# Gated expert layers: all 39 gathers issued in one row with a place each, then the 39 scatters

## The chip, the cores and the metric

One core of one Trainium2 chip runs the whole program. The metric is the device time of one execution in microseconds (us), the median of several. The core has a matrix engine (TensorE, PE), VectorE (DVE), ScalarE (ACT), GpSimd (POOL) and SyncE (SP), and 16 DMA engines that move data between HBM and on-chip memory (SBUF). POOL and SP issue the transfers of this kernel; the page calls POOL's queue q0 (software_dynamic) and SP's q1 (hardware_dynamic).

## The reference

`x` is 8 x 256 tokens of 128 numbers. Six layers follow each other:

```python
x = x + 0.5 * glu(layernorm(x))     # 8 experts, the best 2 of each token
x = x + attention(layernorm(x))
x = x + 0.5 * glu(layernorm(x))     # same weights as above
x = x + 0.5 * mlp(layernorm(x))     # 8 experts, the best 2, plus a shared part
x = x + rwkv(layernorm(x))
x = x + 0.5 * mlp(layernorm(x))
```

In `glu` an expert is `(x @ W0 + b0) * silu(x @ W1 + b1) @ W2 + b2` with 128 inputs and 512 hidden numbers. In `mlp` it is `gelu(x @ W1 + b1) @ W2 + b2`. Everything is float32.

## The kernel before, in words

Each engine has its own program, written out by hand, and semaphores join them. An expert layer (lines 325 to 896) is built by the same functions for both kinds: `m.gated` is true for the two `glu` layers ("gated") and false for the two `mlp` layers ("plain"). It has these steps:

- The tokens are normalised, and their rows go to the HBM tensor `xn_rows`. The router picks two experts for each of the 2,048 tokens, so there are 4,096 assignments. They are sorted by expert into tiles of 128 rows. Each expert's rows begin at a new tile, so up to `NTILE` = 39 tiles are needed, and the program always works through 39.
- DVE builds two tables. `sidx` says where each tile row's result belongs, `gidx` which token it reads. They come from a table that is 0 where a tile row is padding: lines 814 and 815 make of it `sidx` = 4096 and `gidx` = 4096 & 2047 = 0. So every padding row reads token row 0, and its result is dropped by the scatter's bounds check (line 389).
- POOL issues per tile one **gather** (line 380: 128 rows of 512 bytes from `xn_rows` into `xg`) and one **scatter** (line 387: the tile's result `yo` to `y_rows` in HBM). The scatter of tile j waits until DVE has written `yo` of tile j (`_yo`).
- SP issues per tile the weights of its expert (`tile_weights`, line 325): 772.5 KB in a gated layer, 514.5 KB in a plain one. The ring `wt` has 5 places in gated layers and 7 in plain ones, so the load for tile j waits until tile j - 5 (or j - 7) has been through (`_ysb`).
- PE works per gated tile through 1 transpose of `xg` (`tile_in`, line 596), 8 matmuls up (lines 605 and 607), 4 down (line 615) and 1 transpose out (line 622). ACT and DVE form the hidden values between them. In a plain tile there are 4 up (line 661) and 4 down (line 669), with the transposes at lines 650 and 676.
- When all scatters have landed (`_scattered`), SP loads `y_rows` back, and DVE adds them to `x_tok` (line 867).

The two kinds differ in the order of POOL's work, in `moe_pool` (line 404). A plain layer issues all gathers and then all scatters, and `xg` has a place for each tile. A gated layer uses 6 places of `xg` in turn (`xg_place`): the gather of tile j waits until PE has transposed tile j - 6 (`_gT`), and from tile 9 on the gathers and scatters take turns, with the scatter of tile j - 3 behind the gather of tile j + 6. `xg` is 39 places long in either case (line 227). Its semaphores `_xg_in0` to `_xg_in5` are six in both kinds.

The profile's line numbers are those of the file before. The layers are called by their order: first gated layer (about 0 to 176 us of the span), attention, second gated layer (385 to 557 us), first plain layer (557 to 724 us), rwkv, second plain layer (834 to 1000 us).

Of the kernel before, what the change touches and what calls it, by code (L numbers as in the profile page):

```python
# [23 lines left out]
NTILE = (2 * NT * P + E * (TS - 1)) // TS  # L24
NA = -(-NTILE // 2) * 2
SLOTS_BASE = 2 * NT * P
WSLOTS, XSLOTS, PIECES, LAG = 5, 6, 4, 3
BEHIND = 3


PLACES, PLAG, OUT, HIDS = 7, 7, 4, 12
# [90 lines left out]
def build_program(nc, x_in, glu_pack, glu_gate, glu_gate_b, mlp_pack, mlp_gate, mlp_shared, mlp_rows,  # L122
                  attn_pack, rwkv_pack, rwkv_cols, out, stages=("glu", "attn", "glu", "mlp", "rwkv", "mlp")):
    ctx = ExitStack()
    with ctx:
        def sb(name, shape, dt=F32):
            return ctx.enter_context(nc.sbuf_tensor(name, shape, dt))
# [3 lines left out]
        def sem(name):  # L131
            if name not in sems:
                sems[name] = ctx.enter_context(nc.semaphore(name))
            return sems[name]
# [3 lines left out]
        ident = sb("ident", [P, P])  # L138
# [14 lines left out]
        xn_dram = nc.dram_tensor("xn_rows", [NT * P, D], F32)  # L153
# [7 lines left out]
        XT, YO = banks[6][:, 0:TS], banks[7][:, 0:TS]  # L161
# [58 lines left out]
        def shared_place(*tensors):  # L220
            with ExitStack() as place:
                return [place.enter_context(nc.sbuf_tensor(n, s, d)) for n, s, d in tensors]

        xm_tok, xT_sb, wt, eq_a, oh_a, oh_b, xg, xt, act_ring, hid, yt, yo, y_in, sh_tok, mix_w, cv_w = shared_place(
            ("xm_tok", [P, NT, D], F32), ("xT_sb", [P, NBLK, BC], F32), ("weights", [P, WSLOTS, GLU_COLS], F32),
            ("eq_a", [P, 2 * NT, NA], F32), ("oh_a", [P, 2 * NT, NA], R32), ("oh_b", [P, 2 * NT, P], R32),
            ("xg", [P, NTILE, D], F32), ("xt", [P, 4, TS], F32), ("act_ring", [P, 4, TS], F32),
            ("hid", [P, HIDS, TS], F32), ("yt", [P, 3, TS], F32), ("yo", [P, NTILE, D], F32),
            ("y_in", [P, 2, NT, D], F32), ("sh_tok", [P, NT, D], F32),
            ("mix_w", [P, 2, 1024], F32), ("cv_w", [P, 512], F32))  # L230
# [52 lines left out]
        def rstd_pool(pool, st, name, n, slot=0):  # L283
            pool.wait_ge(sem(st + name + "_var"), st.at(name + "_var", n + 1))
            pool.tensor_tensor(rstd[:, slot, :], var_eps[:, slot, :], neghalf[:, :], ALU.pow).then_inc(  # L285
                sem(st + name + "_rstd"), 1)
# [33 lines left out]
        def weight(m, j, first, count):  # L320

            at = (j % m.places) * m.cols + first
            return wt_flat[:, at:at + count]
# [43 lines left out]
                        sem(st + f"_y_in{k}{b}"), 16)  # L367


        def xg_place(m, j):  # L370

            return j if not m.gated else j % XSLOTS

        def gather(pool, n, st, m, j):
            slot = j % XSLOTS
            if j >= XSLOTS and not m.gated:
                pool.wait_ge(sem(st + f"_xg_in{slot}"), st.at(f"_xg_in{slot}", 16 * (j // XSLOTS)))
            elif j >= XSLOTS:
                pool.wait_ge(sem(st + "_gT"), st.at("_gT", j - XSLOTS + 1))
            pool.indirect_dma_start(  # L380
                out=xg[:, xg_place(m, j), :], out_offset=None, in_=xn_dram.ap()[:, :],
                in_offset=bass.IndirectOffsetOnAxis(ap=gidx[:, j:j + 1], axis=0)).then_inc(
                sem(st + f"_xg_in{slot}"), 16)

        def scatter(pool, n, st, m, j):
            pool.wait_ge(sem(st + "_yo"), st.at("_yo", j + 1))
            pool.indirect_dma_start(  # L387
                out=y_dram.ap()[0:2 * NT * P, :], out_offset=bass.IndirectOffsetOnAxis(ap=sidx[:, j:j + 1], axis=0),
                in_=yo[:, j, :], in_offset=None, bounds_check=SLOTS_BASE - 1, oob_is_err=False).then_inc(
                sem(st + "_scattered"), 16)  # L390
# [13 lines left out]
        def moe_pool(pool, n, st, m):  # L404
            for b in range(NBLK):
                pool.wait_ge(sem(st + "_in_var"), st.at("_in_var", b + 1))
                pool.tensor_tensor(scale_in[:, b, :], var_eps[:, b % 2, :], neghalf[:, :], ALU.pow).then_inc(
                    sem(st + "_in_rstd"), 1)
            pool.wait_ge(sem(st + "_xn_out"), st.at("_xn_out", 16 * NBLK))
            pool.wait_ge(sem(st + "_idx"), st.at("_idx", 1))  # L410
            if not m.gated:
                for j in range(NTILE):
                    gather(pool, n, st, m, j)
                for j in range(NTILE):
                    scatter(pool, n, st, m, j)
                for b in range(NBLK):
                    rstd_pool(pool, st, "_out", b, b % 2)
                return
            for j in range(XSLOTS):
                gather(pool, n, st, m, j)  # L420
            for j in range(NTILE):
                if j + XSLOTS < NTILE:
                    gather(pool, n, st, m, j + XSLOTS)
                if j >= BEHIND:
                    scatter(pool, n, st, m, j - BEHIND)
            for j in range(NTILE - BEHIND, NTILE):
                scatter(pool, n, st, m, j)


        def moe_act(act, n, st, m):  # L430
# [159 lines left out]
        def gated_tiles_pe(pe, n, st, m):  # L590
            def tile_in(j):
                slot = j % XSLOTS
                pe.wait_ge(sem(st + f"_xg_in{slot}"), st.at(f"_xg_in{slot}", 16 * (j // XSLOTS + 1)))
                if j:
                    pe.wait_ge(sem(st + "_xt"), st.at("_xt", j))
                nc.tensor.transpose(XT, xg[:, slot, :], ident[:, :]).then_inc(sem(st + "_gT"), 1)

            def up(j, c):
                k, slot = HC * j + c, j % m.places
                if c == 0:  # L600
                    pe.wait_ge(sem(st + "_xt"), st.at("_xt", j + 1))
                    pe.wait_ge(sem(st + f"_w_in{slot}"), st.at(f"_w_in{slot}", 16 * (j // m.places + 1)))
                if k >= 4:
                    pe.wait_ge(sem(st + "_hid"), st.at("_hid", k - 3))
                nc.tensor.matmul(banks[k % 4][:, TS:2 * TS], weight(m, j, c * P, P), xt[:, j % 2, :],  # L605
                                 start=True, stop=True)
                nc.tensor.matmul(banks[k % 4][:, 0:TS], weight(m, j, 512 + c * P, P), xt[:, j % 2, :],  # L607
                                 start=True, stop=True).then_inc(sem(st + "_up"), 1)

            def down(k):  # L610
                j, c = k // HC, k % HC
                pe.wait_ge(sem(st + "_hid"), st.at("_hid", k + 1))
                if c == 0 and j >= 2:
                    pe.wait_ge(sem(st + "_ysb"), st.at("_ysb", j - 1))
                nc.tensor.matmul(YD[j % 2], weight(m, j, 1024 + c * P, P), hid[:, k % 4, :],  # L615
                                 start=c == 0, stop=c == HC - 1).then_inc(sem(st + "_dn"), 1)

            def tile_out(j):
                pe.wait_ge(sem(st + "_ysb"), st.at("_ysb", j + 1))
                if j:  # L620
                    pe.wait_ge(sem(st + "_yo"), st.at("_yo", j))
                nc.tensor.transpose(YO, yt[:, j % 2, :], ident[:, :]).then_inc(sem(st + "_yT"), 1)

            tile_in(0)
            for j in range(NTILE):
                for c in range(HC):
                    up(j, c)
                    k = HC * j + c - LAG
                    if k >= 0:
                        down(k)  # L630
                    if c == 0 and j >= 2:
                        tile_out(j - 2)
                    if c == 1 and j + 1 < NTILE:
                        tile_in(j + 1)
            tile_out(NTILE - 2)
            for k in range(HC * NTILE - LAG, HC * NTILE):
                down(k)
            tile_out(NTILE - 1)
# [930 lines left out]
        def rwkv_dve(v, n, st, m):  # L1569
# [96 lines left out]
            if not prepared(n):  # L1666
                for i in range(11):
# [43 lines left out]
        parts = {"rwkv": (None, rwkv_sp, rwkv_pool, rwkv_act, rwkv_pe, rwkv_dve),  # L1711
                 "attn": (None, attn_sp, attn_pool, attn_act, attn_pe, attn_dve),
                 "glu": (GLU, moe_sp, moe_pool, moe_act, moe_pe, moe_dve),
                 "mlp": (MLP, moe_sp, moe_pool, moe_act, moe_pe, moe_dve)}

        @block.sync
# [122 lines left out]
```

## Time and profile before

| | |
|---|---|
| median of 3 runs | 1008.08 us (1003.9 to 1009.2) |
| the profiled execution | 1001.86 us, of it 1000.1 us between first and last instruction |
| PE busy | 766.3 us (77%) |
| DVE busy | 528.4 us (53%) |
| ACT busy | 471.1 us (47%) |
| POOL busy | 422.0 us (42%) |
| 156 gathers on POOL | 150.4 us, 964 ns each |
| 156 scatters on POOL | 155.4 us, 996 ns each |
| DMA | 153.78 MB, 154 GB/s over the span |

How to read it. "Busy" is the time that an engine spends in instructions. In the lists of instructions, square brackets give how long the engine had been idle before one and what ended that idle time ("issue": nothing that the profile shows). PEclk is the clock granted to PE, with 1.00 for full speed. "DMA share" is the mean busy share of the 16 DMA engines, and GB/s what they moved. MB are millions of bytes; a KB of the issue rows is 1,024 bytes. One profiled execution stands behind all rows, so sums are made against its own 1001.86 us.

### The profile page before, as it was taken

The page shows a single profiled execution, that of the slowest core. Times are in us where ns is not written, and L with a number is a line of the kernel's source. Part 1 is how long each engine was busy: PE and PEld are TensorE (multiplying, and loading weights), DVE is VectorE, ACT ScalarE, POOL GpSimd, SP SyncE. Part 2 cuts the span into 40 slices and gives each one's busy share as a digit, 9 for nine tenths or more (in the row PEclk, how much of TensorE's full clock was granted, in tenths as well). Part 3 has the DMA queues.
Part 4 walks back from the last instruction along what each step waited for, and adds up shares of the span by engine and source line. Part 5 has one row for each costly group of instructions (what it writes and reads, how often), then busy time and mean ns, then how long its engine had stood idle before and what let it go on. Part 6 is the DMA issues. An engine that isn't in the chain of part 4 may idle for free.

```text
span 1000.1 us, 17434 instructions
## 1 busy us (share of the span) xinstructions
PE 766.3 (77%) x5348; PEld 679.3 (68%) x5348; DVE 528.4 (53%) x1591; ACT 471.1 (47%) x1323; POOL 422.0 (42%) x442
## 2 busy tenths in 40 slices
PE   5599994577989877399996799993076897899920
PEld 5599994467777665399995669993033566699910
DVE  5556555687576552655554571211979934711118
ACT  3166663335443443066663317772047644177710
POOL 2266652023222221166762117776183401277751
PEclk9599998788989999599998558997577998599965
DMA  5689994262505001479994246992100001479922
GB/s 156 185 270 317 316 306 133 65 154 57 137 1 137 1 1 43 164 234 313 320 296 159 101 153 208 289 318 73 58 0 1 1 1 43 158 236 278 315 80 73
DMA packets 60651, 153.78 MB, mean 154 GB/s; under 512 B 11082, under 2 KB 29459, under 8 KB 60560
## 3 DMA queue, kind: packets, MB, share of 16 engines
q1 hardware_dynamic: 50576, 134.03, 41.8%
q0 software_dynamic: 9984, 18.65, 6.9%
q8 instruction: 44, 0.72, 0.3%
q14 instruction: 47, 0.39, 0.1%
HBM read 134.21 MB, written 20.25 MB: 154 GB/s over the span
## 4 chain that ended last, share of the span: by engine, by line
PE 62%; DVE 22%; issue 4%; POOL 4%; DMA 4%; ACT 3%; SPq 0%; POOLq 0%; ACTq 0%; DVEq 0%
PE bank L661 7%; PE bank L605 7%; PE bank L607 7%; PE bank L669 7%; PE bank L615 7%; PE bank L1137 3%; PE bank L1127 2%; DVE stats L297 2%; DVE sh_tok L867 2%; POOL y_rows L387 2%; PE bank L583 2%; PE bank L540 2%; PE bank L1100 2%; PE bank L1462 2%; DMA y_in<-y_rows 2%
## 5 line engine op out<-in xcount | busy, mean ns | idle before, releaser
L380 POOL DMA_INDIRECT xg<-xn_rows,gidx x156 | 150.4, 964 | 182.7 <-DVE gidx L815 84.2
L387 POOL DMA_INDIRECT y_rows<-yo,sidx x156 | 155.4, 996 | 71.2 <-issue 40.4
L837 DVE SCALAR_TENSOR_TENSOR hid<-bank,weights,act_ring 128x128 f32<-128x128 f32 x312 | 109.5, 351 | 111.5 <-ACT act_ring L470 111.2
L470 ACT ACTIVATE act_ring<-bank,weights 128x128 f32<-128x128 f32 x312 | 114.7, 368 | 74.3 <-DVE hid L837 41.8
L661 PE MATMUL bank<-xt,weights 128*128 128x128 f32 x624 | 123.5, 284 | 2.7 <-ACT xt L497 2.7
L605 PE MATMUL bank<-xt,weights 128*128 128x128 f32 x624 | 123.1, 279 | 1.0 <-ACT xt L463 0.7
L607 PE MATMUL bank<-xt,weights 128*128 128x128 f32 x624 | 122.5, 279 | 0.0
L615 PE MATMUL bank<-hid,weights 128*128 128x128 f32 x624 | 120.6, 275 | 0.0
L843 DVE COPY yo<-bank 128x128 f32<-128x128 f32 x156 | 44.7, 286 | 143.5 <-PE bank L676 137.7
L669 PE MATMUL bank<-hid,weights 128*128 128x128 f32 x624 | 119.7, 277 | 0.0
L661 PEld LDWEIGHTS bank<-xt,weights 128*128 128x128 f32 x624 | 98.0, 200 | 3.2 <-ACT xt L497 3.2
L605 PEld LDWEIGHTS bank<-xt,weights 128*128 128x128 f32 x624 | 96.3, 195 | 1.9 <-ACT xt L463 1.3
L607 PEld LDWEIGHTS bank<-xt,weights 128*128 128x128 f32 x624 | 96.6, 196 | 0.0
L615 PEld LDWEIGHTS bank<-hid,weights 128*128 128x128 f32 x624 | 94.9, 192 | 0.4 <-DVE hid L837 0.4
L669 PEld LDWEIGHTS bank<-hid,weights 128*128 128x128 f32 x624 | 95.0, 194 | 0.0
L960 POOL TENSOR_TENSOR probs<-probs,rowinv 116x512 f32<-116x512 f32 x36 | 40.4, 1122 | 120.4 <-DVE rowinv L1233 120.4
L504 ACT ACTIVATE hid<-bank,weights 128x128 f32<-128x128 f32 x312 | 89.3, 381 | 0.6
L285 POOL TENSOR_TENSOR rstd<-var_eps,neghalf 128x4 f32<-128x4 f32 x16 | 17.5, 1092 | 117.7 <-DVE var_eps L302 117.7
L1467 PE MATMUL bank<-ident,xn_tok 128*128 128x128 f32 x32 | 6.0, 318 | 55.0 <-DVE xn_tok L1592 45.1
L511 ACT ACTIVATE yt<-bank,weights 128x128 f32<-128x128 f32 x78 | 28.7, 368 | 37.9 <-PE bank L669 37.9
L1467 PEld LDWEIGHTS bank<-ident,xn_tok 128*128 128x128 f32 x32 | 4.2, 160 | 59.4 <-issue 46.8
L553 PE MATMUL bank<-ident 128*128 128x128 f32 x128 | 24.2, 349 | 25.6 <-DVE x_tok L867 15.9
(234 smaller groups left out, 1592.6 us busy)
## 6 DMA issues: line engine op xcount, KB each, us to landing
weights<-glu_pack SPq DMA_DIRECT2D x78, 772.5 KB
weights<-mlp_pack SPq DMA_DIRECT2D x78, 514.5 KB, 5.6
v_sb<-v_rows SPq DMA_DIRECT2D x48, 180.0 KB, 6.2
y_in<-y_rows SPq DMA_DIRECT2D x32, 256.0 KB, 5.3
xn_rows<-xm_tok SPq DMA_DIRECT2D x16, 256.0 KB, 2.4
v_rows<-vd SPq DMA_DIRECT2D x16, 256.0 KB, 3.0
xg<-xn_rows,gidx POOLq DMA_INDIRECT x156
y_rows<-yo,sidx POOLq DMA_INDIRECT x156
```

The source lines that it names most:

```text
L380: pool.indirect_dma_start(out=xg[:, xg_place(m, j), :], out_offset=None, in_=xn_dram.ap()[:, :], in_offset=bass.IndirectOffsetOnAxis(ap=gi ...
L387: pool.indirect_dma_start(out=y_dram.ap()[0:2 * NT * P, :], out_offset=bass.IndirectOffsetOnAxis(ap=sidx[:, j:j + 1], axis=0), in_=yo[:, j ...
L470: act.activation(act_ring[:, k % 4, :], banks[k % 4][:, 0:TS], m.func, bias=weight(m, j, m.bias_act + c, 1)).then_inc(sem(st + "_act"), 1)
L504: act.activation(hid[:, k % HIDS, :], banks[j % 3][:, c * TS:(c + 1) * TS], m.func, bias=weight(m, j, m.bias_act + c, 1)).then_inc(sem(st ...
L605: nc.tensor.matmul(banks[k % 4][:, TS:2 * TS], weight(m, j, c * P, P), xt[:, j % 2, :], start=True, stop=True)
L607: nc.tensor.matmul(banks[k % 4][:, 0:TS], weight(m, j, 512 + c * P, P), xt[:, j % 2, :], start=True, stop=True).then_inc(sem(st + "_up"), 1)
L615: nc.tensor.matmul(YD[j % 2], weight(m, j, 1024 + c * P, P), hid[:, k % 4, :], start=c == 0, stop=c == HC - 1).then_inc(sem(st + "_dn"), 1)
L661: nc.tensor.matmul(banks[j % 3][:, c * TS:(c + 1) * TS], weight(m, j, c * P, P), xt[:, j % 4, :], start=True, stop=True).then_inc(sem(st + ...
L669: nc.tensor.matmul(YD[j % 2], weight(m, j, 512 + c * P, P), hid[:, k % HIDS, :], start=c == 0, stop=c == HC - 1).then_inc(sem(st + "_dn"), 1)
L837: nc.vector.scalar_tensor_tensor(hid[:, k % 4, :], banks[k % 4][:, TS:2 * TS], weight(m, j, m.bias_lin + c, 1), act_ring[:, k % 4, :], ALU ...
L843: nc.vector.tensor_copy(yo[:, j, :], YO if m.gated else turned_out(j)).then_inc(sem(st + "_yo"), 1)
L960: pool.tensor_tensor(pr, pr, rowinv[0:ROWS, u % 4, :].unsqueeze(2).broadcast_to([ROWS, 8, KEYS]), ALU.mult).then_inc(sem(st + "_probs"), 1)
```

## The change

A gated layer now does as a plain one. `xg_place` and `BEHIND` are gone, each tile has its own place in `xg`, all 39 gathers are issued first and then the 39 scatters, and a gather's wait is on the landing of gather j - 6 (the semaphore that it shares with it) where it was on PE. PE's transpose reads place j.

```diff
-        def xg_place(m, j):
-
-            return j if not m.gated else j % XSLOTS
-
         def gather(pool, n, st, m, j):
             slot = j % XSLOTS
-            if j >= XSLOTS and not m.gated:
+            if j >= XSLOTS:
                 pool.wait_ge(sem(st + f"_xg_in{slot}"), st.at(f"_xg_in{slot}", 16 * (j // XSLOTS)))
-            elif j >= XSLOTS:
-                pool.wait_ge(sem(st + "_gT"), st.at("_gT", j - XSLOTS + 1))
             pool.indirect_dma_start(
-                out=xg[:, xg_place(m, j), :], out_offset=None, in_=xn_dram.ap()[:, :],
+                out=xg[:, j, :], out_offset=None, in_=xn_dram.ap()[:, :],
...
+            for j in range(NTILE):
+                gather(pool, n, st, m, j)
+            for j in range(NTILE):
+                scatter(pool, n, st, m, j)
             if not m.gated:
-                for j in range(NTILE):
-                    gather(pool, n, st, m, j)
-                for j in range(NTILE):
-                    scatter(pool, n, st, m, j)
                 for b in range(NBLK):
                     rstd_pool(pool, st, "_out", b, b % 2)
-                return
-            for j in range(XSLOTS):
-                gather(pool, n, st, m, j)
-            for j in range(NTILE):
-                if j + XSLOTS < NTILE:
-                    gather(pool, n, st, m, j + XSLOTS)
-                if j >= BEHIND:
-                    scatter(pool, n, st, m, j - BEHIND)
-            for j in range(NTILE - BEHIND, NTILE):
-                scatter(pool, n, st, m, j)
...
-                nc.tensor.transpose(XT, xg[:, slot, :], ident[:, :]).then_inc(sem(st + "_gT"), 1)
+                nc.tensor.transpose(XT, xg[:, j, :], ident[:, :]).then_inc(sem(st + "_gT"), 1)
```

POOL's own order before, in the first gated layer, from the last of the normalisation (`scale_in`) on; `xg` is written by a gather, `y_rows` by a scatter:

```order
L407 TENSOR_TENSOR scale_in<-var_eps,neghalf 128x4 x4
L380 DMA xg<-xn_rows,gidx 128x128 x10
L387 DMA y_rows<-yo,sidx 4096x128
L380 DMA xg<-xn_rows,gidx 128x128
L387 DMA y_rows<-yo,sidx 4096x128
L380 DMA xg<-xn_rows,gidx 128x128
```

The pair of the last rows goes on until gather 38. The end of the same layer, before the first instruction of attention (`rstd`):

```order
L387 DMA y_rows<-yo,sidx 4096x128
L380 DMA xg<-xn_rows,gidx 128x128
L387 DMA y_rows<-yo,sidx 4096x128 x10
L285 TENSOR_TENSOR rstd<-var_eps,neghalf 128x4
```

Both places of the changed kernel, with its own line numbers:

```order
L400 TENSOR_TENSOR scale_in<-var_eps,neghalf 128x4 x4
L373 DMA xg<-xn_rows,gidx 128x128 x39
L380 DMA y_rows<-yo,sidx 4096x128 x39
L284 TENSOR_TENSOR rstd<-var_eps,neghalf 128x4
```

Gathers 10 to 38 have moved ahead of scatters 0 to 28, and scatter 0 stands behind gather 38 where it stood behind gather 9. The number of instructions is the same, and no other engine's order moves. The second gated layer changes in the same way.

## Rows read from the trace of the kernel before

**Rows 1.** The page's second part, the span in 40 slices of 25 us.
```profile
PE   5599994577989877399996799993076897899920
...
DMA  5689994262505001479994246992100001479922
```

**Rows 2.** Waits, 42 to 172 us: engine and line, releaser, total us, times, longest.
```profile
POOL xg L380 <- PE bank L596: 18.6, 30, 1.2
...
POOL y_rows L387 <- DVE yo L843: 13.7, 7, 2.4
...
PE bank L596 <- DMA xg<-xn_rows,gidx: 4.1, 1, 4.1
...
PE bank L605 <- issue: 0.3, 1, 0.3
```

**Rows 3.** POOL's instructions in order of time, first gated layer: start us, us.
```profile
42.07 1.18 POOL L380 DMA_INDIRECT xg<-xn_rows,gidx  x1 [28.26 <-DVE gidx L815]
...
54.42 0.95 POOL L380 DMA_INDIRECT xg<-xn_rows,gidx  x1 [1.17 <-PE bank L596]
...
57.32 0.97 POOL L380 DMA_INDIRECT xg<-xn_rows,gidx  x1 [0.63 <-PE bank L596]
...
138.48 0.98 POOL L380 DMA_INDIRECT xg<-xn_rows,gidx  x1 [0.61 <-PE bank L596]
...
142.56 1.00 POOL L387 DMA_INDIRECT y_rows<-yo,sidx  x1 [1.79 <-DVE yo L843]
```

**Rows 4.** The same view, first plain layer: first and last gather, first and last scatter.
```profile
596.29 1.05 POOL L380 DMA_INDIRECT xg<-xn_rows,gidx  x1 [32.99 <-issue]
...
644.11 0.94 POOL L380 DMA_INDIRECT xg<-xn_rows,gidx  x1 [0.30 <-issue]
645.36 1.02 POOL L387 DMA_INDIRECT y_rows<-yo,sidx  x1 [0.30 <-issue]
...
694.36 0.98 POOL L387 DMA_INDIRECT y_rows<-yo,sidx  x1 [0.30 <-issue]
```

**Rows 5.** Queues from 131 to 143 us, by queue: packets, MB, share of 16 engines.
```profile
q1 hardware_dynamic: 513, 2.79, 68.0%
q0 software_dynamic: 237, 0.47, 27.9%
```

**Rows 6.** The same from 645 to 651 us, first plain layer.
```profile
q0 software_dynamic: 90, 0.19, 50.4%
q1 hardware_dynamic: 249, 0.91, 49.0%
```

**Rows 7.** The same, q1 alone, from 917 to 923 us, second plain layer.
```profile
q1 hardware_dynamic: 235, 0.88, 46.7%
```

**Rows 8.** Stretches: PE, PEld, DVE, ACT, POOL busy us (instructions), PEclk, DMA share, GB/s.
```profile
119.00:131.00 12.00, 12.00 (x110) 12.00 (x109) 6.55 (x21) 8.25 (x26) 8.10 (x9) 1.00 0.97 325
...
609.00:645.00 36.00, 36.00 (x326) 36.00 (x325) 8.16 (x29) 28.19 (x109) 27.33 (x29) 1.00 0.94 307
...
651.00:657.00 6.00, 4.13 (x35) 3.81 (x34) 0.58 (x2) 2.98 (x12) 4.48 (x5) 1.00 1.01 396
...
923.00:929.00 6.00, 5.16 (x46) 5.00 (x46) 0.68 (x3) 3.61 (x15) 4.58 (x5) 1.00 0.99 370
```

**Rows 9.** PE's instructions in order of time around its pauses: start us, us.
```profile
145.61 0.46 PE L605 MATMUL bank<-xt,weights 128*128 128x128 f32 x2 [0.27 <-issue]
...
647.64 0.27 PE L676 MATMUL bank<-ident,yt 128*128 128x128 f32 x1
...
649.64 0.27 PE L676 MATMUL bank<-ident,yt 128*128 128x128 f32 x1
```

**Rows 10.** DMA issues of the page's sixth part: count, KB each.
```profile
weights<-glu_pack SPq DMA_DIRECT2D x78, 772.5 KB
weights<-mlp_pack SPq DMA_DIRECT2D x78, 514.5 KB, 5.6
```

More of the change, by code:

```diff
@@ L27 @@
 WSLOTS, XSLOTS, PIECES, LAG = 5, 6, 4, 3
-BEHIND = 3
 PLACES, PLAG, OUT, HIDS = 7, 7, 4, 12
```

## The prediction

> **What bounds the kernel now.** I read the slices of the page first [rows 1]. The stretch of the first gated layer (slices 2 to 6) and of the second (17 to 21) shows PE at 9 tenths, and the DMA engines are at 9 as well. So the change lands where two resources are nearly full. The list of waits says which of them is waited for [rows 2]. Apart from the first gather (4.1 us, which comes before the change has any effect), PE waits once inside the first gated layer's tiles, for 0.3 us at L605, and no gather after the first is ever late. It is POOL that waits: 18.6 us for PE ahead of gathers, 13.7 us for DVE ahead of scatters. PE is the bound in a gated layer, and the waits that the change removes are those of an engine with time to spare.
>
> **POOL's new timetable.** The first gather starts at 42.07 us. From gather 9 (54.42) on one gather goes out per tile, and a tile takes 57.32 - 54.42 = 2.90 us [rows 3]. A plain layer shows the new pace: gather 38 starts 644.11 - 596.29 = 47.8 us after gather 0, or 1.26 us apart, and the scatters are (694.36 - 645.36) / 38 = 1.29 us apart [rows 4]. So in the changed kernel gather 38 starts at about 42.1 + 47.8 = 89.9 us instead of 138.48, and scatter 0 at about 91.2.
> Does this make the scatters late at the end? Scatter 30 starts at 142.56, as soon as DVE allows [rows 3], so scatter j can start at 142.56 - 2.90 x (30 - j) = 55.6 + 2.90 j. The new queue can serve it at 91.2 + 1.29 j. The two meet at j = 22, near 120 us. From tile 23 on POOL waits for DVE as it does today, 16 tiles before the end. The tail, the loading of `y_rows` and the next layer follow as before. Cost 0, covered by (39 - 22) x 1.61 = 27 us of spare time on POOL. If PE is delayed, the queues meet earlier.
> The gathers' new wait, on the landing of gather j - 6, is one that the plain layers already have, and their gathers show no idle time beyond the 0.30 us of issue [rows 4]. Cost 0.
> Removed waits: they held POOL alone. PE's transposes find their rows earlier than needed in both versions. Gain 0.
>
> **What is left is the traffic.** The weights of a gated tile are 772.5 x 1,024 bytes = 0.791 MB [rows 10], so over 2.90 us PE needs them at 0.273 MB per us. A gather is 128 x 512 bytes = 0.066 MB. Today a gather and a scatter per tile add 0.045 MB per us (0.318 in all), and 119 to 131 us show this: 325 GB/s, with PE busy 12.00 of 12.00 [rows 8]. In the burst it is 0.273 + 0.066 / 1.26 = 0.325, and 0.324 while the scatters catch up. That is 2% more, and a plain layer's queues reach 396 GB/s when they have a backlog [rows 8]. I cost this 2% at nothing.
>
> **The padding gathers are the term that counts.** 39 tiles have 4,992 rows and there are 4,096 assignments. Worked out from the reference with its inputs, the experts fill 35, 35, 36 and 36 tiles in the four layers, so tiles 35 to 38 of a gated layer (36 to 38 of a plain one) are padding alone. Their gathers read token row 0 128 times each. The trace shows that such gathers are slow, and that they hold up the weights:
> - First plain layer, 645 to 651 us, just behind gathers 36 to 38: q0 takes 50.4% of the DMA time for 0.19 MB, and q1 gets 0.91 MB through [rows 6]. PE needs 0.527 MB [rows 10] per 2.00 us [rows 9], so 1.58 MB in 6 us. The weights fall 0.67 MB or 2.5 us behind. PE then loses 6.00 - 4.13 = 1.9 us between 651 and 657 [rows 8].
> - Second plain layer, 917 to 923 us: 0.88 MB [rows 7], so 2.7 us behind, and PE loses 6.00 - 5.16 = 0.8 us between 923 and 929 [rows 8].
> - First gated layer, 131 to 143 us, where the same sort of gather comes once per tile: q1 gets 2.79 MB through [rows 5] where PE needs 12 x 0.273 = 3.28. It falls 1.8 us behind, and PE pauses for 0.27 us at 145.61 [rows 9].
> In a row a padding gather costs the weights (2.5 + 2.7) / 6 = 0.87 us, spread out 1.8 / 4 = 0.45 us. The ring of weights absorbs 1.8 - 0.3 = 1.5 us in the gated layer, and 2.5 - 1.9 = 0.6 and 2.7 - 0.8 = 1.9 in the plain ones. The change puts the four gathers of a gated layer behind one another, at 86 to 90 us. They then cost 4 x 0.87 = 3.5 us, of which the ring absorbs 1.5. PE stands still for **2.0 us** between about 92 and 106 us, in the middle of a stretch in which it is the bound, and the same in the second gated layer. The pause of 0.3 us at 145.61 goes. Sum: 2 x 2.0 - 0.3 = **+3.7 us**.
> Bounds: if a padding gather costs 0.45 us in a row too, the ring takes it all but 0.3 us, and the sum is 2 x 0.3 - 0.3 = +0.3, or -0.3 if the ring absorbs 1.9. If the ring absorbs only 0.6, it is 2 x 2.9 - 0.3 = +5.5. I take 0.87, since the new order is that of the plain layers, and 1.5, since it is measured in this ring.
> A pause of this length should not cost clock: PE kept 1.00 through the pauses of the plain layers [rows 8].
> Against the profiled execution this gives 1001.9 + 3.7 = 1005.6 us. The median of the runs shown is 6.2 us above that execution; the change is added to the median: 1008.1 + 3.7 = **1011.8 us**.
>
> **Rivals.**
> *The ring absorbs the dip, no change.* While padding packets pass, q0 and q1 share the DMA time about evenly [rows 6]. If they take turns packet by packet, a gated layer gets more through, since its weights come in rows of 772.5 / 128 = 6.0 KB where a plain layer's have 4.0. Then q1 moves 0.91 / 6 x 1.5 = 0.228 MB per us in the dip; over 8 us (four gathers at the plain layers' 2 us each) it falls 8 x 0.045 = 0.36 MB or 1.3 us behind, less than 1.5. PE never pauses, and the sum is -0.3: 1007.8 us. Against it: over 12 us with hot and quiet stretches mixed, q1 reached just 0.233 MB per us [rows 5].
> The Trainium skill, "DMA: Bandwidth & Descriptors", section "Queues, rings and completion order", says that an engine goes round the queues that have work, one packet at a time. By that rule this rival would be the forecast. Rows 6 agree with it as far as the even shares go; no row tells packets of the two sizes apart.
> *Slower: the burst outruns the DMA engines.* In the plain layer's burst the rate is 307 GB/s at a share of 0.94 [rows 8]. If that is about what the engines give in this mixture, the need of 0.325 is missed by 0.017 MB per us from 54 to 91 us and by 0.016 until 120, together 1.1 MB or 4.0 us. With the padding gathers 3.5 + 4.0 - 1.5 = 6.0 us per layer, so +11.7 and 1019.8 us. It decides from a ceiling below 0.319 MB per us on. Against it: 325 GB/s without a wait from 119 to 131, and 396 later [rows 8]. For it: DMA shares of 0.97 leave little room.
> The same page, section Specifications, gives an HBM limit of some 358 GB/s per core. With that the need of 325 is met and this rival falls away; the 396 of the rows is above even that.
> *The burst never forms.* Gather j waits for gather j - 6; should landings in a gated layer take over 6 x 1.26 = 7.6 us, POOL falls back toward the old pace, and nothing changes: 1008.1 us.
> *Faster.* Beyond 120 us the traffic falls to 0.296 MB per us. Nothing on PE waits for that, but the runs spread over 5 us and could show a gain that isn't there: 1003.
>
> **How the numbers follow.** About 0.5% (5 us) is what a measurement of this kernel can tell from no change. Forecast 0.55, with +0.3 to +5.5 as its own range; ring absorbs 0.20; burst outruns 0.14; burst never forms 0.06; faster 0.05. Slower by over 0.5%: the 0.14, and 0.10 of the forecast, where the ring gives little: 0.24. Faster 0.05. The rest, 0.71, is the same within 0.5%. The range takes the forecast's bounds and the spread of the runs around them, and leaves out most of the burst that outruns: 1004 to 1017 us.
>
> **What would show it.** Right: gathers 1.26 us apart to about 90 us; DMA rate below 200 GB/s for 6 to 8 us around 88 to 97 us, q0 taking half of the DMA time; a PE pause at L605 of 1 to 3 us in sum between 92 and 106 us, and again some 380 us later; the pause at 145.61 gone; last scatter later by just PE's pause. Wrong: no pause there (the ring absorbs); pauses before 88 us (the burst outruns); POOL idle before gathers (it doesn't form); the last scatters less than 1.4 us apart, waiting for nothing (POOL late at the end).

## The result, and the profile after

| | before | changed |
|---|---|---|
| median | 1007.52 us (20 runs, 1003.90 to 1011.71) | 1002.58 us (20 runs, 996.58 to 1012.47) |
| ratio, 95% interval | | 0.9955 (0.9936 to 0.9975) |
| the profiled execution | 1001.86 us | 1004.28 us |

The median fell by 4.9 us, where 3.7 us slower was forecast. By the ratio, which is formed from the single runs and is not the quotient of the medians, the changed kernel is 0.45% faster. The profiled execution of the changed kernel is 2.4 us **slower** than that of before. One execution of each is not enough here, and that is the first thing to learn from this case.

The same slices of the page as in [rows 1], of the changed kernel:

```profile
PE   5599994577989877499995699991096898999920
...
DMA  5689993262505001479994248973000001479822
```

PE and DMA are at 9 in the gated layers as they were. POOL's instructions in the first gated layer, in order of time (start us, us), answer to [rows 3]:

```profile
42.09 1.18 POOL L373 DMA_INDIRECT xg<-xn_rows,gidx  x1 [28.27 <-DVE gidx L798]
...
90.26 0.94 POOL L373 DMA_INDIRECT xg<-xn_rows,gidx  x1 [0.30 <-issue]
91.51 1.02 POOL L380 DMA_INDIRECT y_rows<-yo,sidx  x1 [0.30 <-issue]
...
120.03 0.98 POOL L380 DMA_INDIRECT y_rows<-yo,sidx  x1 [0.45 <-issue]
122.92 0.98 POOL L380 DMA_INDIRECT y_rows<-yo,sidx  x1 [1.92 <-DVE yo L826]
```

POOL's timetable came as forecast: the last gather starts at 90.26 us (forecast 89.9), the first scatter at 91.51 (91.2), and from 122.92 on POOL waits for DVE again (forecast near 120).

The stretches behind the padding gathers, as in [rows 8] (PE, PEld, DVE, ACT, POOL busy us, PEclk, DMA share, GB/s), first and second gated layer:

```profile
91.00:97.00 6.00, 6.00 (x56) 6.00 (x55) 3.23 (x11) 4.08 (x13) 4.48 (x6) 1.00 0.98 217
97.00:103.00 6.00, 5.86 (x53) 5.70 (x53) 3.17 (x10) 3.83 (x12) 4.62 (x5) 1.00 1.01 408
...
469.00:477.00 8.00, 8.00 (x74) 8.00 (x74) 4.45 (x14) 5.24 (x17) 6.16 (x7) 1.00 0.85 217
477.00:483.00 6.00, 4.85 (x44) 4.69 (x43) 2.45 (x9) 3.18 (x10) 4.49 (x5) 1.00 1.02 411
```

Queue q1, which carries the weights, from 88 to 97 us and from 467 to 477 us (packets, MB, share of the 16 engines):

```profile
q1 hardware_dynamic: 307, 1.69, 60.5%
...
q1 hardware_dynamic: 301, 1.64, 41.2%
```

And PE's pause in the second gated layer (start us, us, idle before):

```profile
478.84 0.46 PE L588 MATMUL bank<-xt,weights 128*128 128x128 f32 x2 [1.15 <-issue]
```

So the cost that was forecast is there. The DMA rate falls to 217 GB/s for 6 to 8 us and then goes over 400. Weights come through at 1.69 MB in 9 us where PE needs 9 x 0.273 = 2.46, and at 1.64 MB in 10 us where it needs 2.73. PE stands still for 1.15 us in the second gated layer. In the first, its transposes of `xg` run 0.4 us behind those of before from this stretch on. The gated layers are slower, and the kernel is faster.

The time came back in the opening of the first plain layer, the stretch between its first transposed tokens (`enter`, from `xm_tok`) and its first tile (from `xt` and `weights`). These rows are PE's, start us and us: the kernel before, first plain layer, then second.

```profile
561.08 1.12 PE L533 MATMUL bank<-ident,xm_tok 128*128 128x128 f32 x4 [0.76 <-ACT xm_tok L438]
...
600.63 1.49 PE L661 MATMUL bank<-xt,weights 128*128 128x128 f32 x6
...
838.29 1.11 PE L533 MATMUL bank<-ident,xm_tok 128*128 128x128 f32 x4 [2.49 <-ACT xm_tok L438]
...
873.27 1.49 PE L661 MATMUL bank<-xt,weights 128*128 128x128 f32 x6
```

The changed kernel, the same four:

```profile
562.34 0.66 PE L516 MATMUL bank<-ident,xm_tok 128*128 128x128 f32 x4 [0.81 <-ACT xm_tok L421]
...
597.03 1.49 PE L644 MATMUL bank<-xt,weights 128*128 128x128 f32 x6
...
836.46 0.66 PE L516 MATMUL bank<-ident,xm_tok 128*128 128x128 f32 x4 [2.48 <-ACT xm_tok L421]
...
875.87 1.49 PE L644 MATMUL bank<-xt,weights 128*128 128x128 f32 x6
```

The first opening took 600.63 - 561.08 = 39.5 us before and takes 597.03 - 562.34 = 34.7 us now. The same four transposes take 1.12 us in the one and 0.66 us in the other. The second opening goes the other way, 35.0 us before and 39.4 now. The granted clock says why. Stretches of the kernel before and then of the changed one, columns as above:

```profile
561.00:572.00 11.00, 10.92 (x52) 10.92 (x52) 1.38 (x11) 6.80 (x17) 1.85 (x2) 0.50 0.50 167
...
841.00:848.00 7.00, 7.00 (x55) 6.22 (x55) 1.28 (x5) 3.90 (x10) 0.00 (x0) 0.98 0.27 97
```

```profile
561.00:572.00 11.00, 9.75 (x69) 8.11 (x69) 4.04 (x24) 7.94 (x20) 2.63 (x3) 0.97 0.47 155
...
841.00:848.00 7.00, 7.00 (x36) 7.00 (x34) 0.00 (x0) 2.18 (x5) 0.00 (x0) 0.50 0.18 67
```

Between 561 and 572 us the clock was at its lower level (0.50, that is 1.2 GHz) before and is at the upper one (2.4 GHz) for nearly all of the stretch now. PE was busy for 10.92 of these 11 us before, so it did not lack work there; why the clock stayed low all the same, no run here shows. Each plain opening has two lengths, about 35 and 39.5 us, and the short one comes with more of the upper clock. The experiments ask whether that is the whole of the gain.

### The profile page after: what moved, and what is told of

It is laid out like the page before. It is cut to its first block, busy times and chain, and to the rows that moved or that the text cites. A ratio compares the mean times of both kernels' runs of the same rounds, so it can differ in the third digit from the quotient of the medians.

```text
span 1002.5 us, 17434 instructions
## 1 busy us (share of the span) xinstructions
PE 765.7 (76%) x5348; PEld 676.0 (67%) x5348; DVE 528.4 (53%) x1591; ACT 471.2 (47%) x1323; POOL 418.9 (42%) x442
## 4 chain that ended last, share of the span: by engine, by line
PE 62%; DVE 22%; issue 5%; POOL 4%; DMA 4%; ACT 3%; SPq 0%; POOLq 0%; ACTq 0%; DVEq 0%
PE bank L644 7%; PE bank L588 7%; PE bank L590 7%; PE bank L652 7%; PE bank L598 7%; PE bank L1120 3%; PE bank L1110 2%; POOL y_rows L380 2%; DVE stats L296 2%; PE bank L1445 2%; DVE sh_tok L850 2%; PE bank L566 2%; PE bank L523 2%; DMA y_in<-y_rows 2%; PE bank L1083 2%
## 5 line engine op out<-in xcount | busy, mean ns | idle before, releaser
L421 ACT ACTIVATE xm_tok<-x_tok,shift_in,scale_in 128x128 f32<-128x128 f32 x64 | 25.8, 482 | 37.0 <-DVE shift_in L723 37.0
```

## The experiments

Theory C: the change moves the start of the plain layers against the times at which the clock is granted, and that alone makes the gain. Rival G: the new order makes the gated layers themselves faster, and the traces caught untypical executions. "Opening" is first enter to first tile, and "gated tiles" is the time from the start of a gated layer's first matmul up to that of its last, both read from PE's rows of each trace.

| | median us | ratio to before (95%) | profiled execution us | gated tiles us | plain openings us |
|---|---|---|---|---|---|
| before | 1007.52 | | 1001.86 | 113.8, 113.7 | 39.5, 35.0 |
| r16, before | | | 1002.90 | 113.6, 113.5 | 39.6, 35.0 |
| r2, before, hidden delay | 1006.03 | 1.0004 (0.9981 to 1.0027) | 1007.33 | 113.4, 113.8 | 39.6, 39.4 |
| r5, before, one VectorE instruction more | 1004.02 | 0.9995 (0.9969 to 1.0020) | 1004.04 | 113.2, 113.6 | 34.8, 39.5 |
| changed | 1002.58 | 0.9955 (0.9936 to 0.9975) | 1004.28 | 114.0, 114.9 | 34.7, 39.4 |
| r1, changed | 999.54 | 0.9971 (0.9930 to 1.0012) | 1005.38 | 115.2, 114.9 | 34.8, 39.4 |
| r13, changed | | | 1004.37 | 113.8, 114.9 | 34.8, 39.4 |
| r14, changed | | | 1003.66 | 113.7, 115.0 | 34.7, 39.4 |
| r15, changed | | | 998.61 | 114.3, 115.0 | 34.8, 35.0 |
| r6, changed, two such | 1009.39 | 1.0042 (1.0019 to 1.0066) | 1012.71 | 115.5, 115.1 | 39.6, 39.4 |
| r9, changed, other padding rows | 1008.12 | 1.0019 (0.9989 to 1.0048) | 1007.96 | 113.4, 113.5 | 39.8, 39.6 |
| r3, before, plain openings filled | 999.64 | 0.9944 (0.9922 to 0.9967) | 999.65 | 113.2, 113.5 | 33.2, 35.6 |
| r4, changed, filled | 1001.19 | 0.9953 (0.9930 to 0.9976) | 1003.84 | 115.3, 115.5 | 33.3, 35.6 |
| r7, r3 + other rows | 1001.60 | 0.9969 (0.9944 to 0.9993) | 1002.61 | 113.4, 113.2 | 33.8, 36.2 |
| r8, r4 + other rows | 1001.23 | 0.9968 (0.9946 to 0.9989) | 1000.62 | 113.0, 113.2 | 33.7, 36.2 |
| r10, r8 with rows made later | 1000.01 | 0.9938 (0.9914 to 0.9962) | 999.24 | 113.0, 113.5 | 33.4, 35.9 |
| r11, r10, gated filled too | 1000.12 | 0.9952 (0.9925 to 0.9978) | 1004.29 | 111.8, 111.8 | 33.4, 35.9 |
| r12, r11 in the old order | 999.62 | 0.9945 (0.9917 to 0.9973) | 999.54 | 111.8, 111.8 | 33.3, 35.7 |

The kernel before was run again beside r1 to r4, r5 to r8 and r9 to r12, with medians of 1006.90, 1006.42 and 1005.47 us; each ratio is to those runs. One of r7's twelve runs took 2711.16 us, which nothing here explains. Rows without a median have a single execution.

**A second trace of the changed kernel (r1).** No edit.

> The changed kernel once more, for a second trace and for the clock of each run beside that of the kernel before. Theory C (clock by chance of timing): the gated layers themselves are no faster (last scatter of the first at about 163.4 us, of the second at 541 to 543, before: 163.2 and 541.7), and the gain of 5 us comes from runs in which PE has full clock in the opening of one or both plain layers; times stand in steps of 4 to 5 us (about 997, 1002, 1007) and the mean clock rises with each step down. Rival G (the gated layers are faster in most runs, and the one trace is untypical): this trace shows a gated layer that ends 2 us or more earlier than before.

Its gated layers are no faster either: the last scatters start at 164.99 and 543.76 us. Its runs fall in groups: seven at 997.8 to 999.6 us, one at 1005.4 and four at 1011.4 to 1012.5. The steps that C expects are there, and the mean granted clock rises with each step down: 0.842 to 0.846 in the slowest four, 0.850 in the one, 0.854 to 0.859 in the fastest seven. For G nothing speaks here. But the gain is not clear in this repeat: the median is 7.4 us lower, and the interval of the ratio (0.9930 to 1.0012) holds 1, since four of twelve runs are slower than nearly all of the kernel before.

**Delays.** r2 added a VectorE instruction ahead of the final additions:

```diff
             if m.gated:
+                if n == 2:
+                    link(nc.vector.tensor_scalar_add(eq_a[:, 0:30, :], eq_a[:, 0:30, :], 1.0))
                 for b in range(NBLK):
                     mixed(b).then_inc(x_done(n), 1)
```

> The kernel before with one VectorE instruction on scratch data (30 x 40 numbers per partition, some 1.3 us) ahead of the last additions of the second gated layer, so that the first plain layer begins 1.3 us later, as it did in the changed kernel's trace; all gathers as before. Theory C: the clock in the opening of the plain layers falls out another way, and the time does not rise by 1.3 us but falls by 2 to 6 us against before, in some or most runs. Rival G: 1.3 us slower than before.

A miss: the instruction ran at 540.37 us, while DVE was waiting for `y_in` anyway, and delayed nothing. r2 is a repeat of the kernel before, and as such useful, since its execution had both openings long and took 1007.33 us. r5 and r6 put the delay behind that wait:

```diff
                 for b in range(NBLK):
+                    if n == 2 and b == NBLK - 1:   # r5: once, 32 x 40 numbers; r6: twice, 30 x 40
+                        link(nc.vector.tensor_scalar_add(eq_a[:, 0:32, :], eq_a[:, 0:32, :], 1.0))
                     mixed(b).then_inc(x_done(n), 1)
```

> The kernel before with one VectorE instruction on scratch data (some 1.1 us) between the third and the last of the final additions of the second gated layer. In r2_before_late the same instruction lay in a wait for the load of the results and delayed nothing; here it is in the way, so that the first plain layer begins 1.1 us later. Gathers and scatters as before. Theory C (the change moves the start of the first plain layer against the times at which the clock is granted): its opening gets full clock as in the traces of the changed kernel, first enter to first tile 34.7 us instead of 39.5, and the time falls by 2 to 5 us against before although work was added. Rival G (the gated order itself gains): 1.1 us slower than before, opening 39.5 us.

> The changed kernel with two such instructions (some 2.2 us) at the same place. Theory C: the first plain layer's opening loses its clock again (39.5 us), and the time rises by 5 to 7 us against the changed kernel, to about before's time or above. Rival G: 2.2 us slower than the changed kernel, no more.

First enter and first tile of the first plain layer, PE's rows, in r5:

```profile
561.80 0.66 PE L533 MATMUL bank<-ident,xm_tok 128*128 128x128 f32 x4 [0.75 <-ACT xm_tok L438]
...
596.58 1.49 PE L661 MATMUL bank<-xt,weights 128*128 128x128 f32 x6
```

and in r6:

```profile
564.91 1.11 PE L516 MATMUL bank<-ident,xm_tok 128*128 128x128 f32 x4 [0.75 <-ACT xm_tok L421]
...
604.54 1.49 PE L644 MATMUL bank<-xt,weights 128*128 128x128 f32 x6
```

The added instructions took 0.82 us in r5 and 1.60 us together in r6. From the first tile of the second gated layer to the first enter it was 136.8 us before and 137.8 in r5, 138.1 in the changed kernel and 139.4 in r6. With the old order and this delay the opening is the short one, 34.8 us. With the new order and the larger delay it is the long one, 39.6 us. Both traces are as C says and G cannot say. The times go with them. r5 did more work than before and is not slower (0.9995; the gain of 2 to 5 us that I expected is in the median, 1004.02 against 1006.42, but not clear of noise). r6 is 0.42% slower than before, and its median is 6.8 us above that of the changed kernel, measured at another time, for 1.6 us of work; 5 to 7 us were expected.

**The pauses taken out, and the gain goes too (r9).** Rows of padding in tiles 32 to 38 gather 128 different token rows, in all four expert layers. Their results are dropped as before.

```diff
             nc.vector.tensor_scalar(gidx[:, :], sidx[:, :], NT * P - 1, None, ALU.bitwise_and).then_inc(sem(st + "_idx"), 1)
+            link(nc.vector.tensor_scalar(gidx_l[:, :], sidx[:, FULL:NA], NT * P - 1, None, ALU.bitwise_and))
+            link(nc.vector.tensor_scalar(empty[:, :], sidx[:, FULL:NA], float(SLOTS_BASE), own_row[:, 0:1], ALU.is_ge, ALU.mult))
+            nc.vector.tensor_tensor(gidx_l[:, :], gidx_l[:, :], empty[:, :], ALU.add).then_inc(sem(st + "_idx"), 1)
```

`own_row` is 16 times the partition's number, `FULL` is 32, and gathers from 32 on read `gidx_l`.

> The changed kernel, where the padding rows of the last tiles (32 to 38) gather 128 different token rows; the second half of the table for it is made after the first gathers have been let go. No other change, no extra matmuls. Both layers lose their pause: gated tiles 113.0 to 113.5 us. Theory C (clock): the second gated layer then ends as early as in the kernel before, the first plain layer begins where before's did (first enter near 560.5 to 561.2 us), and its opening takes 39.5 us again; so although PE waits 2 us less, the time is not lower than that of the changed kernel but higher, 1003 to 1007 us. Rival G (the gated order gains by itself): 2 us below the changed kernel, 998 to 1000.

```profile
560.90 1.11 PE L523 MATMUL bank<-ident,xm_tok 128*128 128x128 f32 x4 [0.76 <-ACT xm_tok L428]
...
600.66 1.49 PE L651 MATMUL bank<-xt,weights 128*128 128x128 f32 x6
```

These are again first enter and first tile. Gated tiles fell from 114.0 and 114.9 us to 113.4 and 113.5. The plain layer began at 560.90 us, which is before's time, and its opening took 39.8 us. The median is 1008.12 us, 5.5 us above the changed kernel's, although the gated layers take 2 us less. Beside its own runs of the kernel before r9 is equal (1.0019, 0.9989 to 1.0048), so the gain is gone. That is C's sharpest expectation, and it came out (the median a little above the 1003 to 1007 I gave). G expected 998 to 1000.

**The openings filled (r3, r4).** Extra matmuls of the identity keep PE busy where it waits in the plain openings; the 50 of them stand ahead of the first plain layer alone. r4 has the same edit on the changed kernel.

```diff
+            if not m.gated and order[n - 1][1] == "glu":
+                warm(50)
             if n:
                 pe.wait_ge(x_done(n - 1), x_at(n - 1, NBLK))
...
-            warm(8 if n else 16)
+            warm(16 if n == 0 or not m.gated else 8)
...
-                    warm(2)
+                    warm(4 if b == 0 and not m.gated else 2)
...
             if not m.gated:
                 shared(0)
+                warm(8)
```

> The kernel before with extra matmuls on the identity in the openings of the plain layers (50 while PE waits for the end of the second gated layer, 16 instead of 8 at a plain layer's start, 4 instead of 2 once, 8 after the first shared block), so that PE never rests there and keeps full clock. Theory C: 8 to 15 us faster than before (4.7 us per opening, and full clock in the first tiles behind it), with much less spread among runs. Rival G: the clock has no part in it; within 2 us of before.

> The changed kernel with the same extra matmuls. Theory C: with the clock held in the openings, the change shows its own effect alone, which the traces put at PE's pauses around the padding gathers: equal to r3_before_warm or up to 2 us slower. Rival G: 4 to 5 us faster than r3_before_warm.

Both openings are now near their short length in either kernel, and the new order no longer gains: 1001.19 us against 999.64 in the old one. That lies in the 0 to 2 us slower that C expects, though 1.5 us is not clear of noise, and G's 4 to 5 us faster did not come. The clock is not fully held in r4: its runs still spread from 997.55 to 1005.56 us. The size of the gain was a miss: 0.56% or some 6 us, not 8 to 15. The plain tiles are not worth what I thought. A plain layer lasts from its first gather to its last scatter by POOL's queue, 688.88 - 590.79 = 98.1 us in r3 and 694.36 - 596.29 = 98.1 in the kernel before [rows 4]:

```profile
590.79 1.04 POOL L380 DMA_INDIRECT xg<-xn_rows,gidx  x1 [27.85 <-issue]
...
688.88 0.98 POOL L387 DMA_INDIRECT y_rows<-yo,sidx  x1 [0.30 <-issue]
```

**The row that padding reads (r7, r8, r10).** r7 and r8 make all of `gidx` in the new way before the first gather; r10 makes the second part later, with r9's diff.

```diff
-            nc.vector.tensor_scalar(gidx[:, :], sidx[:, :], NT * P - 1, None, ALU.bitwise_and).then_inc(sem(st + "_idx"), 1)
+            link(nc.vector.tensor_scalar(empty[:, :], sidx[:, :], float(SLOTS_BASE), own_row[:, 0:1], ALU.is_ge, ALU.mult))
+            link(nc.vector.tensor_scalar(gidx[:, :], sidx[:, :], NT * P - 1, None, ALU.bitwise_and))
+            nc.vector.tensor_tensor(gidx[:, :], gidx[:, :], empty[:, :], ALU.add).then_inc(sem(st + "_idx"), 1)
```

> The kernel of r3_before_warm (extra matmuls in the plain layers' openings), and padding rows of a tile gather 128 different token rows (16 apart) instead of row 0 each time; their results are dropped as before. Theory H (the DMA slows because 128 reads go to one row): no stretch under 200 GB/s behind the last gathers of the plain layers, their tiles take 78.2 us instead of 79.1 to 80.5, gated tiles 113.1 to 113.4; 1.5 to 3 us faster than r3_before_warm. Rival P (the switch from gathers to scatters makes the dip, not the row): dips and pauses stay, same time.

> The kernel of r4_after_warm with the same different rows for padding. Theory H: PE's pause in the gated layers (1 to 2 us each in r4_after_warm, tiles 115.3 and 115.5 us) is gone, tiles 113.1 to 113.5 us as in the old order, and the kernel is equal to r7_before_warm_rows within 1 us. Rival P: gated tiles stay at 115 us. Rival X (the denser gathers themselves outrun the DMA engines): 114 us or more with no dip.

> r4_after_warm (extra matmuls in the plain openings) with the different rows made as in r9_after_rows_only, so without the 0.5 us per layer that r8_after_warm_rows paid ahead of the first gather. Expected: gated openings 32.5 and 33.5 us as before, gated tiles 113.2 us, 999 us, 2 us below r8_after_warm_rows.

Stretches of r8 where the changed kernel had its dip, and q1 from 88 to 97 us:

```profile
91.00:97.00 6.00, 6.00 (x57) 6.00 (x56) 3.35 (x11) 3.97 (x13) 4.49 (x5) 1.00 0.94 318
97.00:103.00 6.00, 6.00 (x56) 6.00 (x55) 3.21 (x10) 4.14 (x13) 4.77 (x5) 1.00 0.98 327
...
q1 hardware_dynamic: 446, 2.45, 80.6%
```

318 GB/s instead of 217, and 2.45 MB of weights instead of 1.69, which is what PE needs (2.46). r4, which has the same fillers but reads row 0, moved 1.65 MB in these 9 us. The gathers are as dense as in the changed kernel, so neither their density nor the switch to scatters makes the dip: it is the 128 reads of one row. Rivals P and X fall. Gated tiles are 113.0 to 113.5 us in r8 and r10, as in the old order, and the two orders are equal (r7 1001.60, r8 1001.23 us). The times gained less than expected. r7 is not the 1.5 to 3 us faster than r3. One reason can be read: its table costs 0.5 us ahead of each layer's first gather (r10 avoids that and is 1.2 us below r8, where 2 were expected). Another is likely but not tested: the pauses that r7 takes out of the plain layers lay beside POOL's queue, whose length r3 had left at 98.1 us.

**Everything filled (r11, r12).** r11 is r10 with 18 and 20 more matmuls in the opening of the second gated layer and 14 more ahead of the first tile in both gated layers, r12 the same in the old order. `keep` issues identity matmuls into a bank that is free there.

```diff
+            if m.gated and n:
+                keep(18)
             pe.wait_ge(sem(st + "_incl"), st.at("_incl", 1))
...
+            if m.gated and n:
+                keep(20)
             for i in range(PIECES):
...
+            if m.gated:
+                keep(14)
             (gated_tiles_pe if m.gated else plain_tiles_pe)(pe, n, st, m)
```

> r10_after_warm_late with extra matmuls in the gated openings too (18 ahead of the wait for the counts, 20 ahead of the first one-hot piece, both in the second gated layer alone, 14 ahead of the first tile in both). If the clock is granted throughout, the first tiles run at full clock: about 2 to 3 us per gated layer, 994 us. If it is not granted for this, within 1 us of r10_after_warm_late.

> r11_after_warm_all with the old order of gathers and scatters in the gated layers. With the padding's cost gone and the clock held, both theories of the order itself are tested alone: theory C says equal within 1 us, rival G says r11_after_warm_all is 3 us or more faster.

Gated tiles are 111.8 us in both, 1.2 and 1.7 us better than in r10, but the extra matmuls took that back: the openings of the two gated layers grew from 32.5 and 33.4 us (r10) to 33.9 and 39.3 (r11) and to 33.7 and 34.9 (r12). In r11's trace the clock was at its lower level from 391 us to past 403, and the first 18 extra matmuls took 6.47 us, where they took 4.26 at the upper level in r12. r11 did not reach the 994 us of a clock granted throughout; at 1000.12 us it is r10's equal. The two orders are equal within 0.5 us, as C says. G expected 3 us or more.

**Catching an execution below 1000 us (r13 to r16).** One execution each, three of the changed kernel and one of the kernel before.

> The changed kernel, one look. If this execution takes 1000 us or less: theory C expects both plain openings (first enter to first tile) at 34.5 to 35 us and gated tiles at 114 us or more; rival G expects the second plain opening at 39.4 us and gated tiles of 112 us or less. If it takes 1002 us or more: one opening at 39.4.

> The changed kernel, a second look, to catch a fast execution. At 1000 us or less theory C expects both plain openings at 34.5 to 35 us; rival G one opening at 39.4 us and shorter gated tiles.

> The changed kernel, a third look, to catch a fast execution. At 1000 us or less theory C expects both plain openings at 34.5 to 35 us; rival G one opening at 39.4 us and shorter gated tiles.

> The kernel before, one look. Theory C: at 1006 us or more both plain openings take 39.4 us or more; at 1000 to 1004 us one of them takes about 35.

r15 took 998.61 us. Its four rows:

```profile
563.00 0.66 PE L516 MATMUL bank<-ident,xm_tok 128*128 128x128 f32 x4 [0.92 <-ACT xm_tok L421]
...
597.75 1.49 PE L644 MATMUL bank<-xt,weights 128*128 128x128 f32 x6
...
835.25 1.12 PE L516 MATMUL bank<-ident,xm_tok 128*128 128x128 f32 x4 [2.49 <-ACT xm_tok L421]
...
870.22 1.49 PE L644 MATMUL bank<-xt,weights 128*128 128x128 f32 x6
```

Both openings are short, 34.8 and 35.0 us, and the gated tiles are 114.3 and 115.0 us, no shorter than in the other traces of this kernel. r13 (1004.37 us) and r14 (1003.66) have the second opening long, 39.4 us, and r16 (1002.90) has it short, 35.0, as C expects. The second opening stands behind the 998.61 us, and the clocks of the runs extend that to the others. Of the changed kernel's 32 runs (its own 20 and r1's 12), the 16 at 1000 us or less have a mean granted clock of 0.852 to 0.859 (r15: 0.855). The ten at 1002.5 to 1005.4 have 0.849 to 0.851, as the four traces with one long opening have (0.848 to 0.851). The six at 1009.4 to 1012.5 have 0.842 to 0.846, as r6 has with both openings long (0.844). No trace caught the changed kernel in that last state.

The second split begins before the opening, in rwkv. From the first plain layer's first tile to the second plain layer's first enter it is 237.5 to 237.7 us in the three traces with a short second opening (before, r15, r16) and 239.3 to 239.8 in r2, r5, r6, r9 and the other traces of the changed kernel. PE's last long burst in rwkv begins 199.05 us after that tile in before and 199.01 us after it in r2, so the two are level there; then the clock is low for longer in r2. The stretch from 800 to 810 us, before and then r2:

```profile
800.00:810.00 10.00, 9.54 (x51) 7.33 (x49) 3.11 (x6) 4.91 (x8) 0.00 (x0) 0.83 0.00 0
...
800.00:810.00 10.00, 9.46 (x35) 6.38 (x35) 2.41 (x4) 4.02 (x7) 0.00 (x0) 0.67 0.00 0
```

So the second split is worth 4.5 us in the opening and 1.7 ahead of it.

## Why the prediction was wrong

**Right: POOL's timetable,** to 0.4 us at the last gather and the first scatter, and within one scatter at the point where it waits for DVE again. The removed waits gave nothing.

**Right: the padding gathers as the term that counts.** In a row they put the weights 2.46 - 1.69 = 0.77 MB or 2.8 us behind in the first gated layer and 1.09 MB or 4.0 us in the second; 3.5 was forecast. r8 shows the cause directly.

**Mis-sized: what the ring absorbs.** I took 1.5 us from the one pause of the old order. It absorbed 2.8 - 0.4 = 2.4 and 4.0 - 1.15 = 2.9 us in the profiled execution. In r1 the first layer's weights were (2.46 - 1.55) / 0.273 = 3.3 us behind and PE paused for 1.3, so about 2.0 were absorbed there. The seven traces of the new order without edits to its padding average 114.5 and 115.0 us of gated tiles, the five of the old order 113.4 and 113.6. The cost is 1.1 + 1.4 = 2.5 us, not 3.7. The rival in which the ring absorbs all had -0.3 and is off by 2.8 us, where the forecast is off by 1.2; it rested on a shortfall of 1.3 us, and 2.8 and 4.0 were measured. So the Trainium skill's rule of one packet in turn ("DMA: Bandwidth & Descriptors", "Queues, rings and completion order"), by which this rival would have been the forecast, was no better guide to the size than the plain layers' rows. The burst that outruns the engines did not come: q1 had all it needed in r8.

**Wrong: "The tail, the loading of `y_rows` and the next layer follow as before",** and with it "A pause of this length should not cost clock". I carried a delay in the second gated layer to the end of the program one to one. The runs show that it moves the start of the first plain layer, whose opening is 35 or 39.5 us long depending on the granted clock. All five traces of the changed kernel have the short one, all three of the kernel before (r2 among them) the long one, and r9, in which the delay is taken out again, has the long one too (39.8 us). The pause that the prediction priced as a cost is thus what brought the gain. The changed kernel has the short one in most executions, not in all: its six runs of 1009.4 to 1012.5 us look like both openings long. The rows were there before the prediction: the page's PEclk, and two openings of the same program that differ by 39.5 - 35.0 = 4.5 us in one trace. I read the clock inside the pauses only, and not in what follows them.

The sum with what was measured: -4.8 us for the first opening and +2.5 us for the gated layers give -2.3 us. The traces come near it. With the second opening long, before took 1007.33 us (r2), and the changed kernel 1003.66 to 1005.38 (four traces), 2.9 us less in the mean. With it short, before took 1001.86 and 1002.90 us and the changed kernel 998.61 (r15), 3.8 less. The rest of the 4.9 us is likely how often the second opening is short. Of the changed kernel's 32 runs 16 are at 1000 us or less, which r15 and their clocks tie to two short openings. The kernel before has a short second opening too in two of three traces, at 1001.9 and 1002.9 us, where most of its runs lie above 1004. So the second opening falls short in some executions of either kernel; how much more often in the changed one, and what shifts it, is not settled by these traces, and was not tried by an edit between the two layers.

My "faster" case had the right sign with the wrong mechanism, and 0.05 was too little. The result of 1002.58 us lies 1.4 us below the range.

## What to carry to other kernels

When two stretches of the same code differ in length within one trace, look at the granted clock there before costing an edit upstream: a shift of 1 us in when a stretch starts changed its length by 4.8 us (r5), and a delay does not then travel to the end one to one. To judge such an edit, repeat it with the clock's part held as still as fillers can hold it (here r3 against r4, r7 against r8 and r12 against r11); what the new order does on its own was then +1.5, -0.4 and +0.5 us, inside the noise. And give padding an address of its own in each row of a gather. If a spread of 10 us among runs matters, filling the plain openings and giving padding rows of its own is worth more than the order of the gathers: r10, with both, ran at 999.0 to 1001.1 us, where the changed kernel ran at 996.6 to 1012.5.

## What the runs showed of the hardware

- Gathers whose 128 reads of 512 bytes all go to one row of `xn_rows` in HBM slow the rest of the core's DMA. Behind four such gathers in a row the rate was 217 GB/s for 6 to 8 us; with 128 different rows it was 318 GB/s at the same density. In a row they put the weights 2.8 and 4.0 us behind, one per tile 1.8 us.
- PE's clock in a plain opening falls one way or the other with where the opening starts: with first enters at 561.8 to 563.0 us (r1, r5, r13, r15 and the changed kernel among them) it was short; at 560.4 to 561.1 (r2, r9, before) and at 564.9 (r6) it was long. r14 at 561.5 was short and r16 at 562.3 long, so the time since the program's start does not fix it alone. Counted from the first tile of the second gated layer, all eleven traces without fillers fall in line: long at 136.4 to 136.9 us (r9, r2, before, r16), short at 137.6 to 138.3 (r1, r14, r5, r13, changed, r15), long at 139.4 (r6). That count was chosen after the fact, and its upper end rests on one trace.
- A filler of matmuls keeps the upper clock only in part. In r3 and r4 the second plain opening still took 35.6 us, with a granted clock of 0.57 in its last 23 us (848 to 871 us in r3). In r11 the clock was low under the first filler of the second gated layer (0.50 from 403 to 406 us), which took 6.47 us where r12's took 4.26.
